# Attention output turned and normalised on VectorE instead of through TensorE

## The diff under test

The value matmul moves from step 2 to step 0 of its slot, ahead of the first score job. VectorE turns its result in 32x32 blocks straight from PSUM, takes the reciprocal, multiplies, and turns the result again in 32x32 blocks into `oT`. This job, `norm`, stands in step 1. The TensorE transposes, the two ScalarE copies and two places in the ring of banks a unit go.

```diff
         for k in range(PER_SLOT):
             steps += main[at]
             at += 1
+            if 0 <= c < UNITS:
+                steps += {0: [("pv", c)], 1: [("norm", c)]}.get(k, [])
             if a < UNITS:
                 steps += {0: [("max", a, 0)], 1: [("max", a, 1)], 2: [("max", a, 2)],
                           3: [("max", a, 3)], 4: [("max", a, 4)], 5: [("max", a, 5)],
                           8: [("mrow", a)]}.get(k, [])
-            if 0 <= c < UNITS:
-                steps += {2: [("pv", c)], 6: [("olt", c)], 9: [("ot", c)]}.get(k, [])
...
-AUX_JOBS = {"xt", "kv", "vt", "ba", "q", "max", "mrow", "exp", "pv", "olt", "ot", "wo"}
+AUX_JOBS = {"xt", "kv", "vt", "ba", "q", "max", "mrow", "exp", "pv", "wo"}
...
-        rden = sb("rden", [P, 2, 2, 4])
-        on = sb("on", [P, 2, P])
+        rden = sb("rden", [P, 2, 8])
+        on = sb("on", [P, SEQ])
...
-                "pv": lambda u: (ol_ready, u + 1),
-                "olt": lambda u: (on_ready, u + 1),
-                "ot": lambda u: (oT_ready, u + 1),
+                "pv": lambda u: (o_turned, u + 1),
...
-            def olt(step):
-                u = step[1]
-                ps = take_bank(step)
-                pe.wait_ge(ol_ready, u + 1)
-                for n in range(4):
-                    mm = pe.transpose(ps[:, n * P:(n + 1) * P], ol[:, n * P:(n + 1) * P], ident[:])
-                mm.then_inc(aux_filled, 1)
-
-            def ot(step):
-                u = step[1]
-                ps = take_bank(step)
-                pe.wait_ge(on_ready, u + 1)
-                for qt in range(2):
-                    mm = pe.transpose(ps[:, qt * P:(qt + 1) * P], on[:, qt, :], ident[:])
-                mm.then_inc(aux_filled, 1)
...
-                elif kind == "pv":
-                    u = step[1]
-                    wait_filled(act, step)
-                    if u >= 1:
-                        wait_filled(act, ("olt", u - 1))
-                    nc.scalar.copy(ol[:], aux(step)[:]).then_inc(ol_ready, 1)
-                elif kind == "ot":
-                    half, o, b2 = unit(step[1])
-                    t0 = (2 * half + b2) * SEQ
-                    wait_filled(act, step)
-                    nc.scalar.copy(oT[:, o, t0:t0 + SEQ], aux(step)[:, 0:SEQ]
-                                   ).then_inc(oT_ready, 1)
...
-                elif kind == "olt":
+                elif kind == "norm":
+
                     u = step[1]
-                    wait_filled(dve, step)
-                    if u >= 1:
-                        wait_filled(dve, ("ot", u - 1))
-                    v = aux(step)[:].rearrange("p (e a j c) -> p e a j c", e=2, a=2, j=4)
-                    link(nc.vector.reciprocal(rden[:], v[:, :, :, :, HDIM]))
-                    for qt in range(2):
-                        last = nc.vector.tensor_tensor(
-                            on[:, qt, :].rearrange("p (j e c) -> p e j c", j=4, e=2),
-                            v[:, :, qt, :, 0:HDIM],
-                            rden[:, :, qt, :].unsqueeze(3).to_broadcast([P, 2, 4, HDIM]), ALU.mult)
-                    last.then_inc(on_ready, 1)
+                    half, o, b2 = unit(u)
+                    t0 = (2 * half + b2) * SEQ
+                    wait_filled(dve, ("pv", u))
+                    dve.wait_ge(oT_ready, u)
+                    nc.vector.transpose(ol[:], aux(("pv", u))[:]).then_inc(o_turned, 1)
+                    dve.wait_ge(o_turned, u + 1)
+                    v = ol[:].rearrange("p (e b c) -> p e b c", e=2, b=8)
+                    link(nc.vector.reciprocal(rden[:], v[:, :, :, HDIM]))
+                    link(nc.vector.tensor_tensor(
+                        on[:].rearrange("p (b e c) -> p e b c", b=8, e=2), v[:, :, :, 0:HDIM],
+                        rden[:].unsqueeze(3).to_broadcast([P, 2, 8, HDIM]), ALU.mult))
+                    nc.vector.transpose(oT[:, o, t0:t0 + SEQ], on[:]).then_inc(oT_ready, 1)
```

More of the change, by code:

```diff
@@ L293, in mixed_block_kernel @@
         p_masked = sem("p_masked")
-        ol_ready = sem("ol_ready")
-        on_ready = sem("on_ready")
+        o_turned = sem("o_turned")
         oT_ready = sem("oT_ready")
@@ L729, in _ @@
             do = {"xt": xt, "kv": kv, "vt": vt, "ba": ba, "q": q, "ffn1": ffn1, "max": causal_scores,
-                  "mrow": max_rows, "exp": shifted_scores, "pv": pv, "olt": olt, "ot": ot,
+                  "mrow": max_rows, "exp": shifted_scores, "pv": pv,
                   "ffn2": ffn2, "wo": out_proj}
```

## What the kernel has to compute

```python
xn = _layernorm(x, axis=-1)                       # x is (4, 256, 512)
s = _L0_attn_ref(xn, wq, wk, wv, wo)              # 32 heads of 16, one shared key/value head, causal
g = _silu(_L0_ffn_ref(xn, w1, w3, w2, lora_A1, ...))   # hidden width 1376, LoRA rank 16
x = x + s * g
...
scores = jnp.einsum('bqhd,bkd->bhqk', q, k) * scale
probs = softmax(where(causal, scores, -inf))
out = jnp.einsum('bhqk,bkd->bqhd', probs, v).reshape(B, T, C)
return out @ wo
```

## Baseline

| | |
|---|---|
| time, median of 3 runs | 362.9 us (362.26 to 363.05) |
| span of the profiled execution | 361.2 us |
| PE (TensorE) busy | 347.5 us, 96% |
| DVE (VectorE) busy | 234.4 us, 65% |
| ACT (ScalarE) busy | 152.3 us, 42% |
| POOL (GpSimd) busy | 118.4 us, 33% |
| chain that ended last, by engine | PE 84%, DVE 8%, POOL 3% |
| `olt` and `ot` transposes on PE | 64 and 32, busy 9.6 and 6.1 us |
| ScalarE copy to `ol` | 16, mean 585 ns |
| VectorE reciprocal | 16, mean 249 ns |
| VectorE multiply by it, 128 columns | 32, mean 286 ns |
| PE waiting for the split maxima (`mrow`) | 2.0 us in all, 2 times |

### One profiled run, no edit

How to read it: one execution, slowest core, us unless ns; L and a number is a source line. 1 busy time by engine, 2 the same in 40 slices (tenths; PEclk the granted TensorE clock), 3 DMA queues, 4 the chain that set the end, 5 groups by cost and what they waited for, 6 DMA issues and landing times.

```text
span 361.2 us, 5314 instructions
## 1 busy us (share of the span) xinstructions
PE 347.5 (96%) x1731; PEld 258.7 (72%) x1731; DVE 234.4 (65%) x779; ACT 152.3 (42%) x281; POOL 118.4 (33%) x114
## 2 busy tenths in 40 slices
PE   7799998999999999999999999999999998999996
PEld 2567886778777777786687687776566776888885
DVE  7858879857765848757657675767646584452144
ACT  3436334535535435434454354474473365033020
POOL 1642613323422323312232132353743378051000
PEclk9689999999999999999999999999999999999999
DMA  8723223022213213104113102211222232140002
GB/s 277 308 87 95 82 53 97 31 77 74 59 48 74 59 26 94 34 12 106 34 30 82 40 12 72 50 38 53 89 64 77 61 86 87 59 175 0 0 13 105
DMA packets 15883, 26.37 MB, mean 73 GB/s; under 512 B 3024, under 2 KB 4096, under 8 KB 15856
## 3 DMA queue, kind: packets, MB, share of 16 engines
q1 hardware_dynamic: 15856, 26.03, 24.1%
HBM read 17.37 MB, written 2.10 MB: 54 GB/s over the span
## 4 chain that ended last, share of the span: by engine, by line
PE 84%; DVE 8%; POOL 3%; issue 2%; ACT 1%; SPq 0%; DMA 0%; ACTq 0%; DVEq 0%
PE bank L524 19%; PE bank L525 18%; PE bank L526 18%; PE bank L621 4%; PE bank L669 4%; PE bank L655 4%; PE bank L651 3%; PE bank L548 2%; PE bank L625 2%; PE bank L681 2%; POOL stack L1094 2%; PE bank L673 2%; POOL qsplit L1114 2%; PE bank L577 1%; PE bank L570 1%
## 5 line engine op out<-in xcount | busy, mean ns | idle before, releaser
L1003 DVE CUSTOM_DVE_ANT_0 bank<-bank,mask_sel 128x256 f32<-128x256 f32 (+1 forms) x256 | 84.8, 388 | 25.0 <-PE bank L621 20.6
L524 PE MATMUL bank<-xsplit,w 128*128 128x512 f32 (+1 forms) x176 | 72.2, 410 | 0.0
L525 PE MATMUL bank<-xsplit,w 128*128 128x512 f32 (+1 forms) x176 | 69.4, 394 | 0.0
L526 PE MATMUL bank<-xsplit,w 128*128 128x512 f32 (+1 forms) x176 | 69.3, 394 | 0.0
L829 ACT ACTIVATE p<-bank 128x512 f32<-128x512 f32 x96 | 56.5, 598 | 25.2 <-PE bank L655 20.9
L1108 POOL TENSOR_SCALAR_AFFINE_SELECT p<-p 128x512 f32<-128x512 f32 (+1 forms) x48 | 37.5, 787 | 60.4 <-ACT p L829 60.3
L1094 POOL TENSOR_TENSOR w<-weff,w 128x512 fp32r<-128x512 f32 x22 | 28.4, 1293 | 82.7 <-ACT w L757 82.7
L1034 DVE TENSOR_TENSOR w<-g,w 128x512 fp32r<-128x512 f32 (+1 forms) x22 | 23.7, 1095 | 26.4 <-ACT w L855 26.4
L526 PEld LDWEIGHTS bank<-xsplit,w 128*128 128x128 f32 (+1 forms) x176 | 32.7, 186 | 8.3
L525 PEld LDWEIGHTS bank<-xsplit,w 128*128 128x128 f32 (+1 forms) x176 | 33.1, 188 | 6.6
L1003 DVE DVE_READ_ACCUMULATOR2_ANT rowmax<- 128x1 f32 x256 | 36.4, 142 | 0.0
(11 more groups left out here) (106 smaller groups left out, 617.0 us busy)
## 6 DMA issues: line engine op xcount, KB each, us to landing
stack<-qsplit SPq DMA_DIRECT2D x96, 64.0 KB, 2.0
raw<-in_w13T SPq DMA_DIRECT2D x22, 256.0 KB, 2.7
raw<-in_w2T SPq DMA_DIRECT2D x10, 256.0 KB, 2.7
g<-in_x SPq DMA_DIRECT2D x8, 256.0 KB, 4.7
raw<-in_xT SPq DMA_DIRECT2D x8, 256.0 KB, 2.6
outT<-p SPq DMA_DIRECT2D x7, 256.0 KB, 3.6
raw<-in_wq SPq DMA_DIRECT2D x4, 256.0 KB, 2.6
stack<-mrow SPq DMA_DIRECT2D x64, 4.0 KB
```

Of the source, the lines that this page charges most:

```text
L524: pe.matmul(out, w_parts[0], m_parts[0], start=start, stop=False)
L525: pe.matmul(out, w_parts[0], m_parts[1], start=False, stop=False)
L526: return pe.matmul(out, w_parts[1], m_parts[0], start=False, stop=stop)
L1003: last = nc.vector.tensor_tensor_reduce(out=scores, in0=scores, in1=m, scale=1.0, scalar=-3.0e38, op0=ALU.add, op1=ALU.max, accum_out=out)
```

## A guess before measuring

The prediction took TensorE to bound the attention stage. About 10 us of removed TensorE work against 17 us of stalls on VectorE (1.2 us over 14 slots) gave 7 us slower, 369.9 us, range 358 to 377.

## On the chip

The edit cost 5.7% of the run time.

The changed kernel takes 383.1 us (median of 4 runs, 381.2 to 389.2) against 362.6 us (361.6 to 363.1) for the kernel before: 1.0568 of its time, 95% interval 1.052 to 1.0616. That is 20.5 us slower. The profiled execution took 383.9 us, with a span of 382.2.

A forecast was written before the change was run, and what follows sets the result against it.

The forecast's parts named there:

- What TensorE gets rid of: TensorE, attention stage: removed transposes free about 0.6 us a unit, 9 to 10 us over 16 units.
- The length of the job: VectorE, new job behind the first score job: estimated 1.9 us with hand-offs, where it had 0.8.
- one deadline on VectorE: Attention slot: TensorE's one recurring VectorE deadline is transposing the row maxima, after all six score jobs; 1.5 us of slack.
- 1.2 us of stall in each of 14 slots: Attention stage: TensorE stalls waiting for VectorE, 1.2 us taken over 14 slots, 17 us.
- one slot of another kind: The slot shown, first score job at 175.45, maxima transposed at 186.18: TensorE forecast to stall about 1.0 us.
- the sum: Whole kernel: 17 us of TensorE stall against 10 us gained, 7 us slower, 369.9 us.
- The early value matmul shortens TensorE's stretch: Scores to maxima: value matmul (1.42 us) and four transposes leave TensorE's stretch, which shrinks to about 8.95 us.
- The way to the other side: Attention stage: quick block transposes and other slots' slack keep most of the 10 us, about 355 us; chance of faster 0.28.

## Looking back

### Why the direction was right and the size wrong

The changed kernel takes 383.1 us instead of 362.6; 369.9 was forecast, with a range that ended at 377. Its main cause is the place of the new VectorE job (transpose, reciprocal, multiply, transpose): it stands behind the first score job of a unit and ahead of the other five, in an engine that goes through its work in order. VectorE reads the scores late, and TensorE stands still, as the ring of four PSUM banks that the attention jobs share is full. Shown: with only the reciprocal, the multiply and the second transpose moved behind the split of the row maxima, the same instructions take 365.8 us, 17 less. And done from a copy by ScalarE, with the value matmul in its old step, the same job took 372.2 us ahead of the last two score jobs and 360.9 behind the maxima. A slot below is the stretch from one transposition of the row maxima to the next; 14 slots have all the attention jobs.

- **What TensorE gets rid of: 9 to 10 us. Right.** With the value matmul back in its old step and the whole job behind the maxima, done from a copy by ScalarE, TensorE was busy 9.3 us less in 14 slots of the attention stage (186.1 us instead of 195.4).
- **The length of the job: 1.9 us. Right for most units.** The four instructions measure 0.71, 0.25, 0.42 and 0.45 us, 1.9 with the hand-offs. In three units of 16 the multiply took 1.36 us, beside a GpSimd subtraction: at 206.47 it starts 0.2 us behind one that lasts until 207.55, and it ends at 207.83. The Trainium skill, "SBUF — State Buffer", section "Who interferes with whom", says that a VectorE instruction with two SBUF inputs contends with a GpSimd instruction that reads SBUF. The trace agrees: the new multiply reads both operands from SBUF, while the old one, with one operand in PSUM, took 0.28 to 0.29 us each time, beside a GpSimd subtraction (at 241.3 us of the kernel before) too.
- **The forecast had one deadline on VectorE, the transposition of the maxima. Wrong, and the first part of the missing size.** Only 3.5 us of TensorE's waits stand there. 16.7 us (7.9 + 3.6 + 2.3 + 2.0 + 0.9) end with a bank of the ring being read, by the score maximum or by the first transpose, in the midst of the score jobs. A stall there does more than one at the end: it holds back the next score jobs too, so that VectorE, done with what it had, waits for TensorE in its turn. In one slot TensorE waits until 206.2 us and again until 209.1, and then VectorE until 211.6. Slack that is left at the deadline did not pay for either wait.
- **1.2 us of stall in each of 14 slots, 17 us. Too small: this is the step that failed.** The 14 slots grew by 22.3 us although 9.3 us of work had gone, so the stall was about 31 us, 2.2 a slot, the lowered clock included. It is also uneven: two slots did not grow at all, and the four slots in which the gate of the feed-forward stands ahead of the job on VectorE grew by 14.8 us together. The forecast took its mean from one slot of another kind. For that slot it forecast 1.0 us; it grew by 0.8 with about 0.7 of work gone, so its stall was about 1.4.
- **The clock was not in the sum.** Of the 31 us, 18.2 are idle time of TensorE (19.8 us in the 219 of the changed kernel, 1.6 in the 197 of the kernel before), and 13.1 are the same instructions taking longer than in the kernel with the job behind the maxima (199.2 us busy against 186.1). Up to 6.8 of these 13.1 are three stretches at a granted clock of 0.57 to 0.66. The rest is restarting after waits, which the busy time does not show as idle; that is an inference, which agrees with the kernel that had the same job ahead of the last two score jobs: at full clock its TensorE was busy in the stage for 189.6 us, 3.5 more than with the job behind the maxima.
- **The early value matmul shortens TensorE's stretch between scores and maxima. Small by itself:** alone it made the kernel before 363.8 us, 0.6% slower. That it does so by using up slack fits that, but was not traced.
- **The way to the other side, 355 us, would have needed quick transposes and slack to absorb them.** The transposes took what was forecast (0.71 and 0.45 us), and most slots had too little slack where they stood. Even with the whole job behind the maxima the kernel took 360.9 us: in its profile the stage was 7.0 us shorter, and 3.7 of those were lost behind it, to a wait of 2.5 us for a transfer, up to 1.7 us of lowered clock after it, and a wait of 3.1 us (1.4 before) at the end of a chain of merges, casts and splits on the other engines.

What stays open: how much of the 20.5 us the lowered clock alone is worth. No run held the clock up and kept the waits of the changed kernel. Nor did any run give the ring more banks, so what a deeper ring would take off the stall is not shown.

### What to carry to other kernels

Before work is moved from the bounding engine to another, ask where in that engine's order it will stand, and which buffers that engine then frees later: here 1.2 us of VectorE work a unit, moved by five steps, were worth 17 us over 16 units. Count the ring's waits in each slot, not the slack at one deadline in one slot, and look for the slots in which other work already stands ahead of the new job. And check what bounds the stage that follows, for it decides how much of a gain is seen.

### What the runs showed of the hardware

- A 32x32 block transpose of 128x512 fp32 from PSUM took 710 ns on VectorE, one of 128x256 from SBUF 445 ns; from a copy in SBUF the 128x512 one took 701 ns.
- TensorE's granted clock fell to 1.2 GHz within the stage after waits close together (0.99 and 0.55 us until 142 and 144 us; 1.58 and 1.26 until 206 and 209; 0.97 and 0.36 until 265 and 267), and 512-column passes then followed each other at 0.43 us instead of 0.23. But 1.58 and 1.24 us until 82 and 85 us of the same kernel left the clock full, and the kernel with the job ahead of the last two score jobs waited 18.6 us for the score maximum or its split, by waits of 1.5 us at most, and kept its full clock in the stage. So not every wait costs clock.
